# Two experts per indirect transfer, an expert stage in a three-step pipeline, value products two steps late

## The chip, the core and the metric

The kernel runs on one core of a Trainium2 chip, as a single program. The metric is the time of one execution on the device in microseconds (us). Five engines run side by side and are tied together by semaphores that are written out by hand: TensorE (PE, with its weight loads PEld), VectorE (DVE), ScalarE (ACT), GpSimd (POOL) and SyncE (SP, which here only issues transfers). No scheduler is involved: each engine executes its own list in the order in which the code wrote it.

## The reference, cut to what matters

The input `h` is 4 x 1024 tokens of width 128. Four residual blocks follow one another, each on a layer-normed input:

```python
x = L0_attn_h                                          # (4, 1024, 128)
x = x + _L0_attn_ref(_layernorm(x), Wqvk, Wo)          # causal softmax attention, 16 heads of width 8
x = x + _L0_ffn_ref(_layernorm(x), router_w, w_gate, w_up, w_down, ws_gate_up, ws_down)
x = x + _L1_attn_ref(_layernorm(x), Wq, Wk, Wv, Wo, Kq, Kk)   # linear attention, 16 heads of width 64
x = x + _L1_ffn_ref(_layernorm(x), U1, V1, b1, U2, V2, b2)    # low-rank gelu feed-forward
# the second block: 64 experts, 8 per token, at most 64 tokens per expert
    idx = jnp.where(pos < C, flat_e * C + pos, E * C)          # C = 64 slots, E = 64 experts
    xb = zeros(E * C + 1, 128).at[idx].set(x[tok])[:E * C].reshape(E, C, -1)
    h = silu(einsum('ecd,edf->ecf', xb, w_gate)) * einsum('ecd,edf->ecf', xb, w_up)   # F = 96
    y = einsum('ecf,efd->ecd', h, w_down).reshape(E * C, -1)
    routed = segment_sum(y[safe] * weight, tok)                # back to the tokens, summed
    return routed + (silu(x @ ws_g) * (x @ ws_u)) @ ws_down    # and a shared expert for every token
```

## The kernel before

The program is four blocks, one after another, with a barrier between them.

**Block 1, softmax attention** works batch by batch, in 4 groups of 4 heads. A group is walked in 12 steps, `GROUPS`: a step is one tile of 128 keys against a half of 512 queries, of which a diagonal tile needs 512, 384, 256 or 128. In a step `n` PE issues four score products (`scores`, L430, one per head, into three PSUM buffers), ACT takes their exponentials into `probs` (L514), and PE multiplies by the values (`weigh_group`, L445) what the step before left, so `probs` has two buffers. The sums of a finished half are copied out by DVE (`take_sums`, L685), turned by PE (`"out"`, L382) and scaled by DVE. Between these, `d_items` spreads the row maxima of the next group over the steps (`"max"`: PE L350, DVE L554), and on later batches the layer norms, projections, router and the picking of tokens. At the end `"slot"` turns the chosen tokens of each expert into a table `slot_row` of row numbers (DVE L677 to L679), one column per expert and one partition per slot.

**Block 2, the experts.** PE, ACT and DVE first run the shared expert. The 64 experts come in 16 groups of `EG = 4`, with `NB = 4` buffers. For each group POOL issues four indirect gathers (`gather`, L781; 64 rows of `x_rows` each, one expert each) and, when the group is done, four indirect transfers that add the 64 results of an expert to `y_sums[j]` (`add_to_tokens`, L793; four accumulators in DRAM, so that transfers of one group don't touch the same rows; each waits for the one of the group before in the same accumulator, `y_added[j]`). POOL's order is: add group n, gather group n + 4. PE, ACT and DVE go through rounds of four groups: all four are turned (PE L848, DVE copy L918), then all four get gate and up products (L854, L859, ACT Silu, DVE L922), then all four the down products (L866), which DVE multiplies by the gate (`ys`, L927). After each `ys` DVE raises `group_free` and `y_ready` (L930, L931), which POOL and SP wait for. SP loads the weights of group n + 4 then.

**Block 3, linear attention**, goes through 32 tiles of 128 tokens. A tile's four accumulator rows are loaded by SP (L1003) and added by POOL (`combine`, L1024 and L1025); DVE adds them to the residual (`rows_of`, L1286, into `xc`), copies that back (L1288) and takes its statistics (L1289). Features are scaled by POOL (`scale`, L1032) and clamped by DVE (L1327). A tile's projection on PE (L1114) comes in two parts, one behind the masked products (`atT`, L1350) and one behind the state update (L1375). The order of a tile's work on DVE ends with the residual add L1381 and goes on with `rows_of` of the tile three ahead.

**Block 4** is the feed-forward.

## Time and profile before

| | |
|---|---|
| runs | 2406.62, 2413.55, 2415.23 us; median 2413.55 |
| profiled execution | 2415.07 us, of which the span of instructions is 2412.6 |
| busy share | PE 75%, PEld 49%, DVE 66%, ACT 35%, POOL 21% |
| mean granted PE clock | 0.847 of 2.4 GHz |
| first gather of block 2 to the last add | 938.12 to 1201.86 us |
| block 3, first tile loop to its end | about 1300 to 2281 us |

In the timeline a row gives the start, the duration of the named work, the engine, the line, what it writes and reads, and in brackets how long the engine stood idle just before and which engine's work ended that. "issue" there is time in which the engine waited for nothing that the profile shows. Busy shares are means over four blocks with different limits, so the stage has to be looked at, not the share.

### The profile page before, as it was taken

Reading aid. Unit: us, or ns where it says so; the run is one execution under the profiler, and the core shown is the slowest. Engines: PE = TensorE matmul, PEld = TensorE weight load, DVE = VectorE, ACT = ScalarE, POOL = GpSimd, SP = SyncE. Lnnn points to the kernel's source line nnn. Section 1 sums busy time; section 2 is a strip of 40 time slices with the busy share of each in tenths; the row PEclk is TensorE's granted clock in tenths of the full one; section 3 lists DMA queues with packets and bytes.
Section 4 is the critical chain, followed back from the end, with each engine's and each line's share of the span. In section 5 each row is a group of like instructions: output and inputs, shape, how many; then the busy total and the mean of one; then the engine's idle time right before and its main releaser. Section 6 shows DMA issues by size and latency. Waiting matters only on the chain. (4 is left out here: it accounts for less than half of the span.)

```text
span 2412.6 us, 29277 instructions
## 1 busy us (share of the span) xinstructions
PE 1799.6 (75%) x11618; PEld 1177.0 (49%) x11618; DVE 1596.1 (66%) x2366; ACT 834.8 (35%) x1410; POOL 502.2 (21%) x281
## 2 busy tenths in 40 slices
PE   1788888988888874332235888888888888888778
PEld 1234333333333333332224777677776777777722
DVE  4667677566776635110047999999999999998432
ACT  0255543543454451000013444444444343343222
POOL 3000000000000002555522333323333333332100
PEclk9699887877797786555557999999999999999977
DMA  3416002100210002323110000000000000000000
GB/s 90 99 36 166 21 14 75 22 21 15 77 36 14 1 1 68 58 60 59 15 59 11 10 10 10 10 10 10 10 10 10 6 9 10 10 5 1 4 17 17
DMA packets 92611, 71.44 MB, mean 30 GB/s; under 512 B 27425, under 2 KB 84642, under 8 KB 90178
## 3 DMA queue, kind: packets, MB, share of 16 engines
q1 hardware_dynamic: 85314, 64.40, 10.3%
q0 software_dynamic: 7168, 5.25, 1.7%
q8 instruction: 90, 1.47, 0.3%
q14 instruction: 39, 0.32, 0.0%
HBM read 45.17 MB, written 24.30 MB: 29 GB/s over the span
## 5 line engine op out<-in xcount | busy, mean ns | idle before, releaser
L514 ACT ACTIVATE probs<-psS 128x512 f32<-128x512 f32 (+3 forms) x768 | 351.3, 492 | 416.4 <-PE psS L433 255.6
L554 DVE TENSOR_REDUCE row_max<-psD 128x1 f32<-128x128 f32 (+7 forms) x512 | 370.9, 754 | 184.9 <-PE psD L351 179.2
L1032 POOL TENSOR_TENSOR feat<-feat,den 128x2048 f32<-128x2048 f32 x64 | 231.8, 3622 | 683.6 <-DVE den L1321 683.6
L350 PE MATMUL psD<-k_stack,q_stack 72*128 72x512 bf16 (+3 forms) x768 | 251.1, 386 | 76.8 <-DVE row_max L554 50.1
L430 PE MATMUL psS<-q_stack,k_stack 73*128 73x512 bf16 (+3 forms) x768 | 272.4, 371 | 9.2 <-ACT probs L514 6.6
L781 POOL DMA_INDIRECT xs<-x_rows,slot_row x64 | 62.6, 978 | 932.6 <-PEq L822 913.4
L1162 PE MATMUL psD<-v,atT 128*128 128x128 f32 x1024 | 197.0, 285 | 49.5 <-DVEq L1313 46.7
L445 PE MATMUL psO<-probs,v_aug 128*32 128x512 f32 (+3 forms) x1536 | 195.8, 587 | 0.0
L1162 PEld LDWEIGHTS psD<-v,atT 128*128 128x128 f32 x1024 | 157.9, 198 | 70.0 <-DVEq L1313 52.4
L1165 PE MATMUL psD<-state,qfT 128*128 128x128 f32 x896 | 173.2, 275 | 0.0
L1213 ACT ACTIVATE feat<-feat 128x2048 f32<-128x2048 f32 x64 | 122.5, 1913 | 145.8 <-DVEq L1314 145.5
L350 PEld LDWEIGHTS psD<-k_stack,q_stack 72*128 72x128 bf16 x768 | 67.8, 108 | 192.9 <-DVE row_max L554 121.2
L1114 PE MATMUL psD<-wf,xnT 128*128 128x512 f32 x256 | 129.6, 631 | 42.0 <-DVE atT L1350 26.1
L430 PEld LDWEIGHTS psS<-q_stack,k_stack 73*128 73x128 bf16 x768 | 81.7, 107 | 151.9 <-ACT probs L514 71.8
L1320 DVE TENSOR_REDUCE den<-feat 128x32 f32<-128x2048 f32 x64 | 146.0, 2281 | 8.1 <-DVE feat L1312 8.1
L1218 ACT COPY v<-psS 128x512 f32<-128x512 f32 x64 | 37.5, 587 | 313.8 <-PE psS L1121 313.8
L1165 PEld LDWEIGHTS psD<-state,qfT 128*128 128x128 f32 x896 | 136.0, 192 | 0.0
L1175 PE MATMUL psD<-v,feat 128*128 128x128 f32 x1024 | 125.8, 282 | 12.8 <-DVE yh L1363 12.8
L1175 PEld LDWEIGHTS psD<-v,feat 128*128 128x128 f32 x1024 | 120.0, 196 | 20.3 <-DVE yh L1363 20.3
L1143 PE MATMUL psS<-identF,feat 128*128 128x128 f32 x1024 | 127.0, 283 | 2.9 <-DVE feat L1327 2.9
L351 PE MATMUL psD<-mask_qk,identB 128*128 128x128 bf16 x512 | 127.9, 250 | 0.0
L1327 DVE TENSOR_SCALAR feat<-feat 128x2048 f32<-128x2048 f32 x64 | 120.6, 1885 | 0.0
(194 smaller groups left out, 3038.0 us busy)
## 6 DMA issues: line engine op xcount, KB each, us to landing
q_stack<-q_parts SPq DMA_DIRECT2D x48, 192.0 KB
k_stack<-k_parts SPq DMA_DIRECT2D x48, 192.0 KB
y_sums<-xe SPq DMA_DIRECT2D x16, 512.0 KB, 5.4
rows<-y_sums SPq DMA_DIRECT2D x128, 64.0 KB, 1.9
q_parts<-parts SPq DMA_DIRECT2D x4, 768.0 KB, 3.7
k_parts<-parts SPq DMA_DIRECT2D x4, 768.0 KB, 3.5
x_rows<-xe SPq DMA_DIRECT2D x4, 768.0 KB, 3.8
wg<-in_L_ffn_w_gate SPq DMA_DIRECT2D x16, 192.0 KB, 3.9
```

Source lines behind the costliest of these rows:

```text
L350: nc.tensor.matmul(ps[:, k0:k1], q, k_stack[0:KROWS, hd, k0:k1], start=True, stop=k1 < w)
L351: d_give(nc.tensor.matmul(ps[:, w - P:w], identB[:], mask_qk[:], start=False, stop=True))
L430: last = nc.tensor.matmul(ps[:, 0:w], k_stack[:, hd, kt * P:(kt + 1) * P], q_stack[:, hd, q0:q0 + w], start=True, stop=not diag)
L445: last = nc.tensor.matmul(psO[j * VW:(j + 1) * VW, q0 - qh * HALF:HALF], v_aug[:, kt, g * HG + j, :], probs[:, n % 2, j, 0:w], start=kt == ...
L514: nc.scalar.activation(probs[:, n % 2, j, 0:w], psS[:, (S_.pos - 1) % 3, 0:w], ACT.Exp, scale=SCALE).then_inc(exp_done, 1)
L554: d_done(nc.vector.reduce_max(row_max[:, i:i + 1], ps[:, 0:(qt + 1) * P], AX))
L1032: nc.gpsimd.tensor_tensor(f, f, den[:, t % 2, s].unsqueeze(2).broadcast_to([P, 2 * H1, FD]), ALU.mult).then_inc(scaled, 1)
L1114: last = nc.tensor.matmul(ps[:, n * 512:(n + 1) * 512], xnT[:, (t % 2) * P:(t % 2 + 1) * P], wf[:, s, n * HH:(n + 1) * HH, :].rearrange("p ...
L1162: last = nc.tensor.matmul(ps[:, c:c + P], atT[:, hh, :], wide(v1[:, k], hh), start=True, stop=t == 0)
L1165: last = nc.tensor.matmul(ps[:, c:c + P], qfT[:, hh, :], wide(state[:, k], hh), start=False, stop=True)
L1175: last = nc.tensor.matmul(ps[:, c:c + P], feat[:, k, 1, hh].rearrange("p g f -> p (g f)"), wide(v1[:, k], hh), start=True, stop=True)
L1320: dep(nc.vector.reduce_sum(den[:, k, s], feat[:, k, s].rearrange("p h g f -> p (h g) f"), AX))
```

## The change

The value products of the softmax attention are issued two steps behind their scores (`LAG = 2`), with three buffers of `probs`; the copies and turns of the sums move by one step with them. In block 2 one indirect transfer moves two experts: 128 rows, the even expert in partitions 0 to 63 and the odd one in 64 to 127. `y_sums` becomes two accumulators with two sides each, so that the two experts of one transfer never add to the same row; `sum_row` holds the row numbers with the side. The rounds of four groups become a pipeline: pass n turns group n, does gate and up of group n - 1 and down of group n - 2. In block 3 the add to the residual moves from DVE to POOL, and `xc` and its copy are gone. `"slot"` takes eight small DVE operations in place of three.

```diff
+    LAG = 2
-    NACC = 4
+    NACC, SIDE = 2, T + CAP
-    y_sums = [nc.dram_tensor(f"y_sums{a}", (T + CAP, D), F32, kind="Internal").ap() for a in range(NACC)]
+    y_sums = [nc.dram_tensor(f"y_sums{a}", (2 * SIDE, D), F32, kind="Internal").ap() for a in range(NACC)]
-            probs = sb("probs", [P, 2, HG, HALF])
+            probs = sb("probs", [P, LAG + 1, HG, HALF])
...
-                if n == 1 and (g > 0 or not first):
+                if n == LAG and (g > 0 or not first):
                     items.append(("out", b, g - 1, NH - 1) if g > 0 else ("out", b - 1, NG - 1, NH - 1))
-                if n == FILL - 4:
+                if n == FILL - 3:
                     items.append(("out", b, g, 0))
...
-                                if n > 0:
-                                    weigh_group(b, g, n - 1)
+                                if n >= LAG:
+                                    weigh_group(b, g, n - LAG)
...
-                                if n == 0 and g > 0:
+                                if n == LAG - 1 and g > 0:
                                     take_sums(b, g - 1, len(GROUPS) - 1).then_inc(o_free, 1)
...
-                                if n == HALF // P:
-                                    take_sums(b, g, n - 1).then_inc(o_free, 1)
+                                if n == HALF // P + LAG - 1:
+                                    take_sums(b, g, n - LAG).then_inc(o_free, 1)
...
-                        for j in range(EG):
-                            e = n * EG + j
+                        for j in range(EG // 2):
+                            q = n * EG // 2 + j
                             nc.gpsimd.indirect_dma_start(
                                 out=xs[:, n % NB, j, :], out_offset=None, in_=x_rows,
-                                in_offset=bass.IndirectOffsetOnAxis(ap=slot_row[:, e:e + 1], axis=0),
+                                in_offset=bass.IndirectOffsetOnAxis(ap=slot_row[:, q:q + 1], axis=0),
...
                             if n > 0:
                                 pool.wait_ge(y_added[j], 16 * n)
                             nc.gpsimd.indirect_dma_start(
-                                out=y_sums[j], out_offset=bass.IndirectOffsetOnAxis(ap=slot_row[:, e:e + 1], axis=0),
-                                in_=ys[:, e, :], in_offset=None, bounds_check=T + CAP - 1, oob_is_err=True,
+                                out=y_sums[j], out_offset=bass.IndirectOffsetOnAxis(ap=sum_row[:, q:q + 1], axis=0),
+                                in_=ys[:, q, :], in_offset=None, bounds_check=2 * SIDE - 1, oob_is_err=True,
                                 compute_op=ALU.add).then_inc(y_added[j], 16)
...
-                    for i in range(ROUNDS):
-                        for k in range(NB):
-                            pe.wait_ge(group_in[k], 48 * i + 48)
+                    for n in range(NX + 2):
+                        if n < NX:
+                            k = n % NB
+                            pe.wait_ge(group_in[k], 48 * (n // NB) + 48)
+                            pe.wait_ge(rows_in[k], 8 * EG * (n // NB + 1))
...
+                        if 0 < n <= NX:
+                            k = (n - 1) % NB
+                            pe.wait_ge(m_free, base + moved_at(n - 1, 0) + 2)
...
+                        if n > 1:
+                            k = (n - 2) % NB
                             ps = m_take()
+                            pe.wait_ge(m_free, base + moved_at(n - 2, 1) + 2)
...
                         add_up(nc.gpsimd.tensor_tensor(rows[:, k, 0:2], rows[:, k, 0:2], rows[:, k, 2:4], ALU.add))
-                        nc.gpsimd.tensor_tensor(rows[:, k, 0], rows[:, k, 0], rows[:, k, 1], ALU.add).then_inc(combined, 1)
+                        add_up(nc.gpsimd.tensor_tensor(rows[:, k, 0], rows[:, k, 0], rows[:, k, 1], ALU.add))
+                        x = x_all[:, b * NT + t, :]
+                        add_up(nc.gpsimd.tensor_tensor(x, x, rows[:, k, 0], ALU.add))
+                        pool.sem_inc(rows_used, 1)
+                        pool.sem_inc(combined, 1)
...
-                        dep(nc.vector.tensor_tensor(xc[:], x_tile(b, t), rows[:, k, 0, :], ALU.add))
-                        dve.sem_inc(rows_used, 1)
-                        nc.vector.tensor_copy(x_tile(b, t), xc[:])
-                        dep(nc.vector.bn_stats(stat[:, k, :], xc[:]))
+                        dep(nc.vector.bn_stats(stat[:, k, :], x_tile(b, t)))
```

What stands in POOL's list in block 2, from the first gathers on, before:

```order
25 L781 DMA xs<-x_rows,slot_row 64x192 x16
26 L793 DMA y_sums<-ys,slot_row 4160x128 x4
27 L781 DMA xs<-x_rows,slot_row 64x192 x4
28 L793 DMA y_sums<-ys,slot_row 4160x128 x4
29 L781 DMA xs<-x_rows,slot_row 64x192 x4
```

and in the changed kernel:

```order
27 L796 DMA xs<-x_rows,slot_row 128x192 x8
28 L808 DMA y_sums<-ys,sum_row 8320x128 x2
29 L796 DMA xs<-x_rows,slot_row 128x192 x2
30 L808 DMA y_sums<-ys,sum_row 8320x128 x2
31 L796 DMA xs<-x_rows,slot_row 128x192 x2
```

The alternation is the same; each turn has two transfers of 128 rows in place of four of 64. What stands in PE's list in block 2 behind the loop of the shared expert, before:

```order
2785 L848 MATMUL psD<-identF,xs 128x64 x16
2786 L854 MATMUL psS<-xsT,wg 96x64 x4
2787 L859 MATMUL psD<-xsT,wu 96x64 x4
2788 L854 MATMUL psS<-xsT,wg 96x64 x4
2789 L859 MATMUL psD<-xsT,wu 96x64 x4
2790 L854 MATMUL psS<-xsT,wg 96x64 x4
2791 L859 MATMUL psD<-xsT,wu 96x64 x4
2792 L854 MATMUL psS<-xsT,wg 96x64 x4
2793 L859 MATMUL psD<-xsT,wu 96x64 x4
2794 L866 MATMUL psD<-wd,hid 64x128 x16
2795 L848 MATMUL psD<-identF,xs 128x64 x16
```

and in the changed kernel (`identF,xs` is the turn of a group, `wg` and `wu` gate and up, `wd` down):

```order
2785 L863 MATMUL psD<-identF,xs 128x128 x4
2786 L870 MATMUL psS<-xsT,wg 96x64 x4
2787 L875 MATMUL psD<-xsT,wu 96x64 x4
2788 L863 MATMUL psD<-identF,xs 128x128 x2
2789 L870 MATMUL psS<-xsT,wg 96x64 x4
2790 L875 MATMUL psD<-xsT,wu 96x64 x4
2791 L884 MATMUL psD<-wd,hid 64x128 x4
2792 L863 MATMUL psD<-identF,xs 128x128 x2
2793 L870 MATMUL psS<-xsT,wg 96x64 x4
2794 L875 MATMUL psD<-xsT,wu 96x64 x4
2795 L884 MATMUL psD<-wd,hid 64x128 x4
```

The first down products now stand behind three turned groups and two pairs of gate and up, not behind four of each, and every pass ends with the down products of one group. What stands in DVE's list in block 3 where one tile ends and the next begins, before:

```order
680 L1320 TENSOR_REDUCE den<-feat 128x32
681 L1321 RECIPROCAL den<-den 128x32
682 L1381 TENSOR_TENSOR x_all<-x_all,psO 128x128
683 L1286 TENSOR_TENSOR xc<-x_all,rows 128x128
684 L1288 COPY x_all<-xc 128x128
685 L1289 BN_STATS stat<-xc 128x6
686 L1291 BN_AGGR mv<-stat 128x2
```

and in the changed kernel:

```order
672 L1331 TENSOR_REDUCE den<-feat 128x32
673 L1332 RECIPROCAL den<-den 128x32
674 L1392 TENSOR_TENSOR x_all<-x_all,psO 128x128
675 L1300 BN_STATS stat<-x_all 128x6
676 L1302 BN_AGGR mv<-stat 128x2
```

The add of two SBUF operands and the copy are gone from DVE; they stand as one add behind the two of `combine` in POOL's list. In block 1 the copy of the sums moves one step within DVE's list; before, in the second group of the first batch (`row_max` the maxima, `stat` the next batch's norm):

```order
28 L554 TENSOR_REDUCE row_max<-psD 128x1 x3
29 L685 COPY o_sb<-psO 128x512
30 L561 RECIPROCAL rsum<-psD 128x16
31 L563 TENSOR_TENSOR wv<-psD,rsum 128x4x32
32 L554 TENSOR_REDUCE row_max<-psD 128x1 x14
33 L582 BN_STATS stat<-x_all 128x6 x8
34 L585 BN_AGGR mv<-stat 128x2 x8
35 L685 COPY o_sb<-psO 128x512
```

and in the changed kernel:

```order
28 L559 TENSOR_REDUCE row_max<-psD 128x1 x7
29 L694 COPY o_sb<-psO 128x512
30 L566 RECIPROCAL rsum<-psD 128x16
31 L568 TENSOR_TENSOR wv<-psD,rsum 128x4x32
32 L559 TENSOR_REDUCE row_max<-psD 128x1 x10
33 L587 BN_STATS stat<-x_all 128x6 x8
34 L590 BN_AGGR mv<-stat 128x2 x8
35 L559 TENSOR_REDUCE row_max<-psD 128x1 x4
36 L694 COPY o_sb<-psO 128x512
```

The first copy now stands behind seven maxima of its group, not three; the second has four maxima between the statistics and itself.

## Rows read from the trace of the kernel before

**Rows 1.** Windows of a round of block 2 and of block 3's tiles.

```profile
core 0: us, PE busy (x) PEld busy (x) DVE busy (x) ACT busy (x) POOL busy (x), PEclk, DMA share, GB/s
980.00:1045.00 65.00, 20.36 (x115) 19.29 (x114) 6.11 (x12) 1.52 (x4) 38.40 (x32) 0.53 0.29 57
1303.00:2216.00 913.00, 788.83 (x5634) 665.46 (x5634) 831.59 (x928) 372.52 (x492) 295.65 (x114) 0.99 0.03 8
```

**Rows 2.** Lines: POOL's transfers (xcount | busy us, mean ns | idle before, releaser).

```profile
L781 POOL DMA_INDIRECT xs<-x_rows,slot_row x64 | 62.6, 978 | 932.6 <-PEq L822 913.4 <-issue 16.8 <-DMA y_sums<-ys,slot_row 2.4
L793 POOL DMA_INDIRECT y_sums<-ys,slot_row x64 | 90.7, 1417 | 91.3 <-DVEq L931 73.0 <-issue 18.0 <-DVEq L930 0.3
```

**Rows 3.** Timeline of block 2: first turn, one round, the end.

```profile
963.40 0.46 PE L848 MATMUL psD<-identF,xs 64*128 64x64 f32 x4
...
1003.34 0.96 POOL L781 DMA_INDIRECT xs<-x_rows,slot_row  x1 [0.30 <-issue]
...
1005.90 0.66 PE L848 MATMUL psD<-identF,xs 64*128 64x64 f32 x4 [11.34 <-issue]
...
1031.11 1.54 PE L854 MATMUL psS<-xsT,wg 128*96 128x64 f32 x8 [0.52 <-DVE xsT L918]
...
1041.54 7.08 PE L866 MATMUL psD<-wd,hid 96*64 96x128 f32 x32
...
1045.19 1.44 POOL L793 DMA_INDIRECT y_sums<-ys,slot_row  x1 [16.83 <-DVEq L931]
...
1200.46 1.40 POOL L793 DMA_INDIRECT y_sums<-ys,slot_row  x1 [0.30 <-issue]
...
1214.33 0.20 POOL L1008 MEMSET atT<- 128x128 f32 x1 [12.46 <-POOLq L762]
```

**Rows 4.** Transfers of block 2: median us from issue to landing.

```profile
xs<-x_rows,slot_row POOLq DMA_INDIRECT x64, 2.5
y_sums<-ys,slot_row POOLq DMA_INDIRECT x64, 3.0
```

**Rows 5.** Timeline: the last operation of `"slot"`.

```profile
936.48 0.19 DVE L679 TENSOR_SCALAR slot_row<-row_f 64x64 int32<-64x64 f32 x1
```

**Rows 6.** Lines: the residual add on DVE, all 32 tiles.

```profile
L1286 DVE TENSOR_TENSOR xc<-x_all,rows 128x128 f32<-128x128 f32 x32 | 101.8, 3180 | 4.1
```

**Rows 7.** Timeline of block 3: one tile's turn, POOL, DVE and PE.

```profile
1821.65 1.40 POOL L1025 TENSOR_TENSOR rows<-rows 128x128 f32<-128x128 f32 x1
...
1823.68 1.23 DVE L1308 TENSOR_REDUCE ext<-psD 128x16 f32<-128x1024 f32 x1 [0.34 <-PE psD L1114]
...
1831.42 3.62 POOL L1032 TENSOR_TENSOR feat<-feat,den 128x2048 f32<-128x2048 f32 x1 [8.37 <-DVE den L1321]
...
1831.63 3.56 DVE L1286 TENSOR_TENSOR xc<-x_all,rows 128x128 f32<-128x128 f32 x1
...
1837.34 1.96 PE L1114 MATMUL psD<-wf,xnT 128*128 128x512 f32 x4 [0.92 <-DVE atT L1350]
```

**Rows 8.** Waits of PE, whole span (us in total, times, longest).

```profile
PE psD L1114 <- DVE atT L1350: 26.1, 28, 1.3
```

**Rows 9.** Timeline of block 3's first three tiles, DVE and POOL.

```profile
1260.62 2.23 DVE L1320 TENSOR_REDUCE den<-feat 128x32 f32<-128x2048 f32 x1
...
1260.78 7.24 POOL L1032 TENSOR_TENSOR feat<-feat,den 128x2048 f32<-128x2048 f32 x2 [16.04 <-DVE den L1321]
1263.15 1.40 DVE L1286 TENSOR_TENSOR xc<-x_all,rows 128x128 f32<-128x128 f32 x1
1264.70 3.41 DVE L1288 COPY x_all<-xc 128x128 f32<-128x128 f32 x1
...
1287.07 3.49 DVE L1288 COPY x_all<-xc 128x128 f32<-128x128 f32 x1
```

**Rows 10.** Lines: PE's value products and the turn of their sums.

```profile
L445 PE MATMUL psO<-probs,v_aug 128*32 128x512 f32 (+3 forms) x1536 | 195.8, 587 | 0.0
L382 PE MATMUL psD<-identF,o_sb 128*128 128x128 f32 x128 | 26.1, 340 | 37.2 <-DVE o_sb L685 33.7 <-DVE v_aug L689 3.5
```

**Rows 11.** Timeline of block 1, PE: the turn of the sums at its shortest and longest.

```profile
138.72 0.63 PE L382 MATMUL psD<-identF,o_sb 128*128 128x128 f32 x4 [0.58 <-DVE o_sb L685]
155.44 1.08 PE L382 MATMUL psD<-identF,o_sb 128*128 128x128 f32 x4 [3.15 <-DVE o_sb L685]
```

More of the change, by code:

```diff
@@ L402, in item @@
                             ps = d_take()
-                            d_give(nc.tensor.transpose(ps[0:CAP, 0:E], slot_key[:], identF[0:E, 0:E]))
+                            for m in range(2):
+                                last = nc.tensor.matmul(ps[m * CAP:(m + 1) * CAP, 0:E], slot_key[:], identF[0:E, 0:E], start=True, stop=True)
+                            d_give(last)
                         elif kind == "xT+":
@@ L757, in build, with moved_at @@
             y_ready, y_added = sem("y_ready"), [sem(f"y_added{a}") for a in range(NACC)]
-            ROUNDS = E // EG // NB
             SH_ROUNDS = T // CH // 2
-            M_SH, M_EX = 4, 3 * NB
+            M_SH = 4
+            NX = E // EG
+            def moved_at(n, what):
+                steps = [(i - w, w) for i in range(NX + 2) for w in range(3) if 0 <= i - w < NX]
+                return steps.index((n, what)) + 1
             with nc.Block() as block:
@@ L766, in _ @@
                     sp.dma_start(wsd[:], ws_down).then_inc(ws_in, 16)
-                    for n in range(ROUNDS * NB):
+                    for n in range(NX):
                         k, e = n % NB, slice(n * EG, (n + 1) * EG)
@@ L881, in _ @@
                         G_.leave(SH_ROUNDS, 2)
-                    for i in range(ROUNDS):
-                        G_.enter(0, NB)
-                        for k in range(NB):
-                            act.wait_ge(g_full, G_.step())
-                            nc.scalar.activation(act_g[:, k], psS[0:F, (G_.n - 1) % 2, 0:GROUP_SLOTS], ACT.Silu
-                                                 ).then_inc(g_free, 1)
-                        G_.leave(1, NB)
+                    for n in range(NX):
+                        act.wait_ge(g_full, G_.step())
+                        nc.scalar.activation(act_g[:, n % NB], psS[0:F, (G_.n - 1) % 2, 0:GROUP_SLOTS], ACT.Silu
+                                             ).then_inc(g_free, 1)
                 @block.vector
@@ L955, in build @@
             upper = sb("upper", [P, P])
-            rows = sb("rows", [P, 2, NACC, D])
-            xc = sb("xc", [P, D])
+            rows = sb("rows", [P, 2, 2 * NACC, D])
             ext = sb("ext", [P, 2, 2, H1])
@@ L1001, in _ @@
                             sp.wait_ge(rows_used, n - 1)
-                        for a in range(NACC):
-                            sp.dma_start(rows[:, n % 2, a, :], y_sums[a][n * P:(n + 1) * P, :]).then_inc(gathered[n % 2], 16)
+                        for a in range(2 * NACC):
+                            first_row = a % 2 * SIDE + n * P
+                            sp.dma_start(rows[:, n % 2, a, :], y_sums[a // 2][first_row:first_row + P, :]
+                                         ).then_inc(gathered[n % 2], 16)
                 @block.gpsimd
```

118 lines of the change are left out of this document (59 added, 59 removed).

## The prediction

> **What bounds the kernel now.** I read the windows first, one per stage, because the busy shares of the page are means over four blocks. The reader is to see two stages in which different engines are short. In a round of block 2 (65 us for four groups) POOL is busy for 38.4 us and PE for 20.4, at a granted clock of 0.53, close to the lower level of 1.2 GHz; no engine is full [rows 1]. The lines and the timeline say why: POOL alternates between gathers of 0.98 us and adds of 1.42, each with an idle 0.30 in front, and then stands for 16.8 us until DVE hands over the first results of the next round [rows 2, 3]. So a round is POOL's issue of 16 gathers and 16 adds (16 x 1.28 + 16 x 1.72 = 48 us) plus one trip through PE and DVE (17 us), one after the other. In block 3 the picture is another: DVE is busy for 832 of 913 us, PE for 789, and PE's clock is 0.99 [rows 1]. Block 1 I read by the lines of its value products, which show no idle time of PE in front of them, and of the turn of their sums, which does [rows 10].
>
> **Block 2, the price of a transfer of 128 rows.** No row has one. Below, it costs POOL what 64 rows cost (0.98 and 1.42); above, twice that (1.96 and 2.84), since nothing is done in it more than once per row. Gather and add have the same count of rows and differ by 0.44 us, so a part of the price does follow what is done for each row; I therefore take the middle, 1.47 and 2.13. A POOL turn for a group (two adds, two gathers, four gaps of 0.30) is then 2 x 2.43 + 2 x 1.77 = 8.4 us; at the lower bound 6.0, at the upper 10.8, against 12.0 now. The Trainium skill speaks for the lower bound: the page DMA: Bandwidth & Descriptors, section Anatomy of one DMA (SWDGE path), says of descriptor generation that "You can emit a lot of descriptors before the incremental cost shows up". By that sentence the turn would be the 6.0 us of the lower bound.
>
> **Block 2, the trip that can't be hidden.** Add n follows pass n + 2 of PE, and that pass begins with the turn of group n + 2, whose rows must have come. From the end of a gather (1003.34 + 0.96) to the turn it takes 1.6 us now; I add 0.3 for twice the rows (estimated: the landing of 2.5 us has little in it that could double). Then the turn 0.66, one pair of gate and up 2.6 (four pairs fill 1031.11 to 1041.54), and from the start of the down products to the add 3.65 (1041.54 to 1045.19), with 0.1 for the second DVE operation: 9.0 us in all [rows 3, 4]. Beside it POOL issues only add n - 1 and gather n + 3, one turn. Two groups therefore take a turn plus 9.0 us or two turns, whichever is longer: per group (8.4 + 9.0) / 2 = 8.7 us; at the lower price (6.0 + 9.0) / 2 = 7.5, at the upper 10.8, where POOL alone decides. The weights hide: SP is released with the results, and these rows are asked for only after the add that follows.
>
> **Block 2, the sum.** The shared expert ends as now. Its handover is later by about 1.1 us: five more small DVE operations at 0.19 or a little more and one more product [rows 5]. The first turn is then at 964.5 (963.40 now). To the first add it is three turns and two pairs (7.2 us), the 3.65 and about 0.5 for a copy in between: 975.8. Twelve periods of 8.7 bring the thirteenth add to 1080.2; the last four groups have no gathers behind them and take 4 x 2 x 2.43 = 19.4 plus a wait of 3.5 for their pass, which ends the adds at 1103. Before, the last add ended at 1201.86 [rows 3]. The gain is 99 us; at the lower price the same sum ends at 1082 (119 us), at the upper at 1130.5 (71 us). The 12.5 us from the last add to block 3 I keep [rows 3].
>
> **Block 3.** The add on DVE costs 101.8 us in 32 tiles, but this isn't work: it starts 0.2 us after POOL's scaling and ends with it (1831.63 + 3.56 against 1831.42 + 3.62) [rows 6, 7]. Taking it off frees 3.6 us of DVE per tile, and I don't count that as gain. What waits behind it is PE's next projection, and that wait is 0.92 us in the tile shown, 26.1 us in all, in 28 tiles; earlier PE is busy with the masked products, so DVE would only wait for PE [rows 7, 8]. I take 26. The first three tiles have no PE to hide behind: 4.9 us of add and copy in the second (1263.15 to 1268.1) are on DVE's chain and go; of the copy of 3.49 in the third I take 2, since the POOL operation that held it must be over before the clamp that follows [rows 9]. Together 33 us, with bounds of 5 (only the second tile) and 60 (twice the listed waits, if the earlier statistics shorten others too). The add on POOL costs POOL under 1.4 us a tile, beside 8.4 us in which it stands idle [rows 7]. The statistics that now come first read one operand; a reduction of one operand ran at 2.23 us inside a POOL operation and wasn't held [rows 9], so they don't inherit the wait.
>
> **Block 1.** I cost the late value products at nothing. A product of step n - 1 needs that step's exponentials, and the fourth score product of step n, which stands ahead of it on PE, already waits for an exponential of step n itself, since there are three score buffers. ACT needs a probability buffer that was read two steps back before and three steps back now, in both cases in the pass just behind it. So there is no wait to remove, and the row has 0.0 us of idle time [rows 10]. What moves is the copy of the sums in DVE's list. The turn on PE waits 33.7 us for it in 29 places, at best 0.58 us [rows 10, 11]. Where a batch's statistics stood ahead of it (3.15) and where a picking step did, it now goes first; but one copy per group now stands behind four large maxima where it stood behind three small ones. If every wait fell to its best the gain would be 33.7 - 29 x 0.58 = 17 us; if sixteen copies went from 0.58 to 2.0, half way to the longest, the loss would be 23. I take 0.
>
> **The sum.** The profiled execution took 2415.1 us, 1.5 above the median of the runs. 2415.1 - 99 - 33 + 0 = 2283, and 2282 on the scale of the median.
>
> **Rivals.**
> - The price of a transfer stays that of 64 rows. For: POOL's spans differ little from one transfer to the next and each has a fixed gap in front. Against: the adds cost half as much again as the gathers. Then the trip of 9.0 us bounds the groups: 2415 - 119 - 33 = 2263. If PE, busier, were granted 2.4 GHz there, the trip falls to about 6.5 and the period to 6.3: another 15 us, 2248. This is the time by the skill's sentence above too.
> - The price doubles. For: the difference of gather and add. Then POOL is full in block 2 and 2415 - 71 - 33 = 2311.
> - The add on POOL holds DVE's clamp. For: POOL's second add and the clamp already meet (1.40 us) [rows 7], and a third operation lengthens that stretch; against: DVE is then at L1308, from PSUM, at 1823.68. If 28 tiles lost 1.4 us the 33 would be gone: about 2320. The Trainium skill (SBUF, State Buffer, section Who interferes with whom) says that whichever of two such operations issues first gets the shared ports and the other "fully blocks"; the pair in rows 7 agrees, with 3.56 against 3.62 us.
> - It ends slower: the adds wait for each other. There are two accumulators now, and each add waits until the add of the group before has landed in the same one. Now 3.0 us from issue to landing lie in 12 us [rows 4]. This decides if an add of 128 rows takes longer than a period of 8.7 us to land, and the kernel is slower once it takes more than 17 us (132 us of gain over 16 groups is 8.2 more for each). Against: 3.0 us would have to grow almost sixfold. At 20 us: about 2465.
> - The change of block 1 doesn't stay neutral: 2266 or 2306 by its bounds.
>
> **How the numbers follow.** Forecast (middle price) 0.38; price once 0.30; price twice 0.22; the clamp held 0.04; adds late 0.06, half of it slower than before. Block 1's bounds lie over all of these. The likeliest gives 2282, by itself 2262 to 2304. The first three cases together, with their spread cut at both ends, give 2238 to 2330. About 0.5% (12 us) is what a measurement of this kernel can tell from no change: faster 0.94, same 0.02, slower 0.04.
>
> **What would show it.** In block 2: spans of the 128-row transfers between 1.0 and 2.0 (gathers) and 1.4 and 2.8 (adds), one period of 7.5 to 10.8 per group, POOL's wait for DVE down from 17 us per round to a few us per pair of groups, the first add near 976 and the last near 1103. In block 3: no wait of PE's L1114 projection for `atT`, DVE's share falling below PE's, tiles shorter by 0.9 us. In block 1: the same length within 20 us. The forecast is wrong if the period comes from the adds' landing, if DVE's statistics or clamps show durations of over 3 us, or if block 1 moves by more than its bounds, which would most likely be PE's granted clock going another way.

## The result and the profile after

The changed kernel took 2322.0 us (median of 4 runs, 2318.2 to 2327.0) against 2413.7 for the kernel before (4 runs): a ratio of 0.963, 95% interval 0.960 to 0.965. The forecast was 2282, its range 2238 to 2330. The profiled execution of after took 2318.2 us with a span of 2316.5.

Three cuts of the span show where the time went: the first gather (block 2 begins), the memset of `atT` on POOL (block 3 begins), the end.

| | to the first gather | first gather to block 3 | block 3 to the end | span |
|---|---|---|---|---|
| before | 938.1 | 276.2 | 1198.3 | 2412.6 |
| after | 1001.5 | 146.7 | 1168.4 | 2316.5 |
| difference | +63.4 | -129.5 | -29.9 | -96.1 |

Block 2 gave more than forecast, blocks 3 and 4 together about as much, and block 1, at which the forecast put nothing, took half of block 2's gain away.

**Block 2.** First the timeline of after (start, duration, engine, line; in brackets the idle time before and what ended it): first gather, first add, a stretch of the steady part, last add, start of block 3.

```profile
1001.48 1.24 POOL L796 DMA_INDIRECT xs<-x_rows,slot_row  x1 [976.53 <-PEq L837]
...
1034.27 1.61 POOL L808 DMA_INDIRECT y_sums<-ys,sum_row  x1 [22.24 <-DVEq L947]
...
1062.96 1.61 POOL L808 DMA_INDIRECT y_sums<-ys,sum_row  x1 [1.80 <-DVEq L947]
...
1069.51 1.61 POOL L808 DMA_INDIRECT y_sums<-ys,sum_row  x1 [0.30 <-issue]
...
1071.81 0.66 PE L863 MATMUL psD<-identF,xs 128*128 128x128 f32 x2 [4.78 <-issue]
...
1077.90 1.61 POOL L808 DMA_INDIRECT y_sums<-ys,sum_row  x1 [2.15 <-DVEq L947]
...
1139.09 1.54 POOL L808 DMA_INDIRECT y_sums<-ys,sum_row  x1 [0.30 <-issue]
...
1148.13 0.20 POOL L1018 MEMSET atT<- 128x128 f32 x1 [7.50 <-POOLq L777]
```

The 17 us in which POOL stood once per round [rows 3] are gone. Two groups take 14.94 us (1062.96 to 1077.90), 7.5 each: one add has its results waiting, the next stands for 2 us. From the last add to block 3 it is 7.5 us, where 12.46 stood [rows 3].

The lines of after, POOL's transfers, then PE's value products and the turn of their sums (count | busy, mean ns | idle before):

```profile
L796 POOL DMA_INDIRECT xs<-x_rows,slot_row x32 | 34.2, 1068 | 986.0 <-PEq L837 976.5 <-issue 6.7 <-DMA y_sums<-ys,sum_row 2.4
L808 POOL DMA_INDIRECT y_sums<-ys,sum_row x32 | 50.6, 1583 | 44.9 <-DVEq L947 35.3 <-issue 7.4 <-DMA y_sums<-ys,sum_row 2.2
L449 PE MATMUL psO<-probs,v_aug 128*32 128x512 f32 (+3 forms) x1536 | 216.4, 646 | 0.0
L384 PE MATMUL psD<-identF,o_sb 128*128 128x128 f32 x128 | 31.1, 391 | 30.6 <-DVE o_sb L694 24.8 <-DVE v_aug L698 5.8
```

A transfer of 128 rows costs POOL 1.07 and 1.58 us where 64 rows cost 0.98 and 1.42 [rows 2]: 9 and 12% more for twice the rows. The turn's wait for the copied sums did not grow; it fell from 33.7 to 24.8 us [rows 10]. But the records of the value products take 646 ns each instead of 587, the same 1536 of them. The landing of the transfers (median us from issue):

```profile
xs<-x_rows,slot_row POOLq DMA_INDIRECT x32, 3.1
y_sums<-ys,sum_row POOLq DMA_INDIRECT x32, 3.3
```

2.5 and 3.0 before [rows 4]; of POOL's idle time ahead of the adds 2.2 us in all were ended by a landing.

**Block 3.** Windows in the layout of [rows 1]: ten groups of block 2 in after, then block 3's loop of tiles from its first masked products' `atT` to its last residual add, of before and of after.

```profile
1048.34:1123.41 75.07, 42.57 (x262) 37.71 (x263) 16.89 (x40) 3.79 (x10) 53.28 (x40) 0.50 0.57 123
```

```profile
1303.69:2281.04 977.35, 845.93 (x6101) 718.23 (x6099) 867.85 (x974) 387.87 (x518) 306.52 (x117) 0.99 0.03 8
```

```profile
1232.93:2179.22 946.29, 839.83 (x6101) 716.50 (x6099) 770.93 (x918) 387.90 (x518) 319.18 (x145) 0.99 0.03 8
```

The loop is 31.1 us shorter. DVE is now below PE in it (771 us of DVE to 840 of PE, where it was 868 to 846), and PE's waits no longer contain the projection's wait for `atT` [rows 8]. The idle time has changed sides: DVE now waits for PE's products (21.0 us in 8 places before), and the projection only for DVE's `state`, as long as before. Waits of after (total, times, longest):

```profile
DVE atT L1361 <- PE psD L1165: 104.2, 64, 7.0
...
PE psD L1128 <- DVE state L1386: 14.6, 26, 0.6
```

**Block 1.** One wide window over block 1, first of before, then of after (busy time and count of PE, PEld, DVE, ACT, POOL, then PE's granted clock, where 1.00 is 2.4 GHz and 0.50 is 1.2):

```profile
100.00:930.00 830.00, 680.86 (x4442) 296.70 (x4440) 545.71 (x1037) 370.65 (x788) 0.00 (x0) 0.83 0.15 38
```

```profile
100.00:930.00 830.00, 745.48 (x4247) 319.83 (x4249) 517.54 (x947) 355.20 (x751) 0.00 (x0) 0.71 0.14 37
```

PE is busier and does less: 4247 products in 745 us against 4442 in 681, at 0.71 instead of 0.83. (The counts are records of the trace.) The same two windows, each up to its kernel's own first gather, hold the same work:

```profile
100.00:938.12 838.12, 681.17 (x4443) 296.83 (x4441) 551.09 (x1062) 371.49 (x789) 0.00 (x0) 0.82 0.15 38
```

```profile
100.00:1001.48 901.48, 773.90 (x4443) 334.66 (x4441) 553.75 (x1067) 373.86 (x788) 0.00 (x0) 0.71 0.14 35
```

For the same 4443 records PE is busy 92.7 us longer, and its idle time fell from 157 to 128 us; together these are the 63 us. Four windows of 1 us of after at one fall of the clock, and behind them two windows around it:

```profile
476.00:477.00 1.00, 1.00 (x14) 0.45 (x13) 1.00 (x2) 0.49 (x1) 0.00 (x0) 1.00 0.60 123
477.00:478.00 1.00, 0.27 (x2) 0.03 (x2) 1.00 (x2) 0.38 (x1) 0.00 (x0) 1.00 0.83 180
478.00:479.00 1.00, 0.41 (x2) 0.44 (x3) 0.44 (x1) 0.00 (x0) 0.00 (x0) 0.60 0.50 98
479.00:480.00 1.00, 1.00 (x7) 0.82 (x6) 0.26 (x1) 0.00 (x0) 0.00 (x0) 0.50 0.09 16
...
463.00:477.00 14.00, 13.37 (x115) 5.50 (x114) 6.68 (x11) 8.74 (x22) 0.00 (x0) 1.00 0.30 66
480.00:511.00 31.00, 30.06 (x131) 11.40 (x129) 16.56 (x25) 11.79 (x23) 0.00 (x0) 0.50 0.00 1
```

In the middle of this fall PE stands still at a turn. The timeline of the same place: the four large maxima of the step, the copy behind them, the turn that waited 1.32 us for it.

```profile
474.55 3.30 DVE L559 TENSOR_REDUCE row_max<-psD 128x1 f32<-128x512 f32 x4 [0.89 <-PE psD L353]
...
477.76 0.68 DVE L694 COPY o_sb<-psO 128x512 f32<-128x512 f32 x1
...
478.59 1.09 PE L384 MATMUL psD<-identF,o_sb 128*128 128x128 f32 x4 [1.32 <-DVE o_sb L694]
```

Then PE runs for 31 us at the lower level, 97% busy, 4.2 products per us where it did 8.2. In such a stretch PE itself is nearly full. This gives the theory **A1** to test: the turn's standing still, placed behind four large maxima, brings the clock down. Its rivals: block 1's loss comes from the other two parts (**N**), or from another property of the new order on PE than this wait (**A2**). A third came with the later runs: any added work of PE keeps the clock up, wherever it stands (**A3**).

### The profile page after: what moved, and what is told of

It is laid out like the page before. It is cut to its first block and busy times, and to the rows that moved or that the text cites. A ratio compares the mean times of both kernels' runs of the same rounds, so it can differ in the third digit from the quotient of the medians.

```text
span 2316.5 us, 29112 instructions
## 1 busy us (share of the span) xinstructions
PE 1876.9 (81%) x11589; PEld 1196.9 (52%) x11589; DVE 1501.5 (65%) x2323; ACT 836.8 (36%) x1410; POOL 448.3 (19%) x250
## 3 DMA queue, kind: packets, MB, share of 16 engines
q8 instruction: 90, 1.47, 0.3%
## 5 line engine op out<-in xcount | busy, mean ns | idle before, releaser
L352 PE MATMUL psD<-k_stack,q_stack 72*128 72x512 bf16 (+3 forms) x768 | 292.0, 444 | 51.3 <-DVE row_max L559 20.6
L434 PE MATMUL psS<-q_stack,k_stack 73*128 73x512 bf16 (+3 forms) x768 | 304.3, 412 | 10.6 <-ACT probs L519 8.0
L796 POOL DMA_INDIRECT xs<-x_rows,slot_row x32 | 34.2, 1068 | 986.0 <-PEq L837 976.5
L449 PE MATMUL psO<-probs,v_aug 128*32 128x512 f32 (+3 forms) x1536 | 216.4, 646 | 0.0
L434 PEld LDWEIGHTS psS<-q_stack,k_stack 73*128 73x128 bf16 x768 | 88.3, 116 | 204.5 <-issue 111.7
L352 PEld LDWEIGHTS psD<-k_stack,q_stack 72*128 72x128 bf16 x768 | 82.8, 122 | 135.1 <-DVE row_max L559 66.1
L1331 DVE TENSOR_REDUCE den<-feat 128x32 f32<-128x2048 f32 x64 | 146.0, 2282 | 8.4 <-DVE feat L1323 8.4
L1361 DVE TENSOR_TENSOR atT<-psD,upper 128x1024 f32<-128x1024 f32 x64 | 78.4, 1225 | 104.2 <-PE psD L1165 104.2
L353 PE MATMUL psD<-mask_qk,identB 128*128 128x128 bf16 x512 | 141.4, 276 | 0.0
```

What stands on the lines that cost most here:

```text
L352: nc.tensor.matmul(ps[:, k0:k1], q, k_stack[0:KROWS, hd, k0:k1], start=True, stop=k1 < w)
L353: d_give(nc.tensor.matmul(ps[:, w - P:w], identB[:], mask_qk[:], start=False, stop=True))
L434: last = nc.tensor.matmul(ps[:, 0:w], k_stack[:, hd, kt * P:(kt + 1) * P], q_stack[:, hd, q0:q0 + w], start=True, stop=not diag)
L449: last = nc.tensor.matmul(psO[j * VW:(j + 1) * VW, q0 - qh * HALF:HALF], v_aug[:, kt, g * HG + j, :], probs[:, n % (LAG + 1), j, 0:w], sta ...
L1331: dep(nc.vector.reduce_sum(den[:, k, s], feat[:, k, s].rearrange("p h g f -> p (h g) f"), AX))
```

## The experiments

Each is compared with runs of the kernel before on the same chip. "Block 1" below is the time to the first gather in the profile (938.1 before, 1001.5 after), "clock" the granted clock in 100:930 (where block 1 ends before 930, this takes in the start of block 2).

### Which part lost the 63 us

First the kernel before with the late value products alone (`LAG` two, three buffers).

> The kernel before with the late value products alone (two steps late, three buffers of probabilities); blocks 2 to 4 as before. Theory A, the lost 63 us belong to this part: the first gather of block 2 starts near 1000 us instead of 938, the span is 2412.6 + 63 = about 2476 and the ratio about 1.026, with PE's granted clock in 100:930 near 0.71 as in the changed kernel. Rival N, the 63 us come from something that the two other parts put into block 1 (the larger sums cleared at the start, the slot operations) or from the layout of the whole program: block 1 ends near 938 and the ratio is 1.00.

Measured: 2486.9 us, ratio 1.029 (1.021 to 1.037); block 1 1005.3, clock 0.70. Alone, this part makes the kernel slower by 3%. Then the changed kernel without it:

```diff
-    LAG = 2
+    LAG = 1
...
-                if n == FILL - 3:
+                if n == FILL - 4:
```

> The changed kernel with the value products one step late and two buffers again, paired transfers and pipelined expert stage kept. Theory A: block 1 ends near 938 us as before, blocks 2 to 4 keep what they gave (130 + 30 us), so the span is 2412.6 - 160 = about 2253 and the ratio about 0.934. Rival N: block 1 keeps its 63 us and the time stays at about 2320, ratio 0.96.

Measured: 2263.2 us, ratio 0.935 (0.928 to 0.943); block 1 950.6, clock 0.81. N falls; the two runs agree on the part. (The 12 us between 950.6 and 938.1 lie within the kernel before's own scatter: its runs on these chips go from 2402 us at a mean clock of 0.852 to 2445 at 0.832.)

### The place of the turn

In the changed kernel the turn `("out", ...)` moves behind the step's maxima in the list that PE and DVE share:

```diff
-                if n == LAG and (g > 0 or not first):
-                    items.append(("out", b, g - 1, NH - 1) if g > 0 else ("out", b - 1, NG - 1, NH - 1))
-                if n == FILL - 3:
-                    items.append(("out", b, g, 0))
                 if g + 1 < NG or not last:
...
                         items.append(("row", b2, g2, 0))
+                if n == LAG and (g > 0 or not first):
+                    items.append(("out", b, g - 1, NH - 1) if g > 0 else ("out", b - 1, NG - 1, NH - 1))
+                if n == FILL - 3:
+                    items.append(("out", b, g, 0))
```

> The changed kernel, value products two steps late as in it, with one thing moved: in the two steps where the sums are turned (the transposes of the copied sums), the turn stands behind the step's maxima in the common list of PE and DVE instead of ahead of them, so that PE reaches it later and DVE has had the time of the maxima for the copy. Theory A1, PE's clock falls because PE stalls about 1.3 us at the turn, behind a copy that stands behind four large maxima: the stall goes, the clock stays up, block 1 ends near 938 and the ratio is about 0.934 (2253 us). Rival A2, the clock falls for another reason of the late products (the order of wide score products and of value products on PE): the stall goes but block 1 still ends near 1000, ratio about 0.96.

Measured: 2211.7 us, ratio 0.916 (0.909 to 0.922); block 1 899.1. The line of the turn and the window up to the first gather of this run:

```profile
L384 PE MATMUL psD<-identF,o_sb 128*128 128x128 f32 x128 | 25.8, 338 | 2.8 <-DVE o_sb L694 2.1
```

```profile
100.00:899.06 799.06, 662.14 (x4444) 295.56 (x4441) 546.37 (x1067) 368.37 (x788) 0.00 (x0) 0.84 0.15 39
```

The wait is down from 24.8 to 2.1 us, the clock up from 0.71 to 0.84, block 1 102 us shorter. The 23 us of the wait are not what was won: PE's idle time up to the first gather is 137 us where the changed kernel had 128, since its waits for `row_max` grew from 20.6 to 60.3 us in the whole run. What fell is PE's busy time for the same work, from 774 to 662 us, at the higher clock. The same move with the value products one step late, as before:

> The value products one step late (as before), paired transfers and pipelined experts kept, and the turn of the sums behind the step's maxima. Theory A1: the turn's wait of 0.6 to 3.1 us goes here too; the clock fell in part of the groups of before as well (0.85 in 100:870), so block 1 ends somewhat ahead of 938, by up to 20 to 40 us, ratio 0.92 to 0.934. Rival A2: the place of the turn is nothing to the clock, the time is that of the version with the turn ahead, ratio about 0.934.

Measured: 2206.8 us, ratio 0.913 (0.906 to 0.919); block 1 897.2. This is the fastest median of the study, not separable from the version just above. So once the turn stands behind the maxima, the lateness of the products is worth nothing either way, as the prediction argued for the products themselves; and the move gives some 50 us (950.6 to 897.2) in the order of before too. With only the first of a group's two turns moved:

> The changed kernel with only the first of a group's two turns (step 2) moved behind its step's maxima; the second (step 6) stays ahead of them. If each turn's wait costs alike, half of the 110 us that moving both gave comes back: about 2267 us, ratio 0.937, clock in 100:930 about 0.78. If one wait is enough to bring the clock down in a group, nearly nothing comes back: about 2310, ratio 0.955. If the first one alone was to blame: about 2215, ratio 0.916.

Measured: 2225.3 us, ratio 0.923 (0.918 to 0.928); block 1 911.6, clock 0.83, 13.3 us of wait left. The first turn, in step 2, carries 90 of the 102 us (97 of 110 by the medians), with 11.5 of the 22.7 us of wait that both give up. What a turn's place costs does not go by the length of its wait.

### Filling PE's wait with useless work

Two products are added ahead of the turn's own wait; the transposes overwrite their result.

```diff
                             ps = d_take()
+                            for _ in range(2):
+                                nc.tensor.matmul(ps[:, 0:HALF], identF[:], rank[:], start=True, stop=True)
                             pe.wait_ge(o_free, b * (NG * NH) + NH * g + i + 2)
```

> The changed kernel with the turn where it has it, and ahead of each of the 32 turns two products more on PE (128x128 by 128x512, f32), whose result the transposes overwrite; such a product takes about 0.62 us (mean of 256 of them in block 3), so PE has about 1.2 us of work where it waits 0.9 us on average for the copied sums. This adds 32 x 1.2 = 40 us of PE work, of which the 25 us of the present wait are hidden. Theory A1, PE's standing still at the turn brings the clock down: the clock in 100:930 rises from 0.71 to about 0.84, block 1 ends 80 us earlier less some 15 us of added work, so about 2255 us, ratio 0.935. Rival A2, the clock follows from the order of the work and not from this wait: the clock stays near 0.71 and the time is 2322 + 15 = about 2337, ratio 0.97.

Measured: 2224.9 us, ratio 0.917 (0.911 to 0.923); block 1 905.2. The lines of the added products and of the turn, and the wide window:

```profile
L383 PE MATMUL psD<-rank,identF 128*128 128x512 f32 x128 | 75.2, 719 | 0.0
L386 PE MATMUL psD<-identF,o_sb 128*128 128x128 f32 x128 | 20.4, 284 | 0.2
```

```profile
100.00:930.00 830.00, 697.39 (x4658) 314.39 (x4656) 555.71 (x1081) 377.37 (x799) 8.41 (x8) 0.91 0.16 42
```

PE has 75 us more to do (the expectation said 40: one f32 product stands as two records in the trace, 128 for 64) and the kernel is 97 us faster than the changed one by the medians (ratios to before 0.917 and 0.963). Up to the first gather PE is busy for 674 us, the added work included, where the changed kernel had 774. So the time was the clock's, not the work's. But this run fits two readings: the standing still is gone, or PE has more to do. The next run separates them: the same products behind the turn, ahead of the step's next maximum (`i` 7 and 21 of a group).

> The changed kernel with the same added work as in the version that filled the turn (two products of 128x128 by 128x512, f32, 32 times, their result overwritten), but behind the turn, ahead of the next maximum's products, so that PE still stands still at the turn for the copied sums. Theory A1, it is this standing still that brings the clock down: the clock in 100:930 stays near 0.71 and the added 40 us of work come on top, 2322 + 40 = about 2360, ratio 0.975. Rival A3, any work that PE gets in this part of a group keeps the clock up, wherever it stands: clock near 0.91 and a time near 2225, ratio 0.917.

Measured: 2281.0 us, ratio 0.947 (0.941 to 0.953); block 1 956.5.

```profile
L352 PE MATMUL psD<-rank,identF 128*128 128x512 f32 x128 | 85.1, 801 | 0.1
L387 PE MATMUL psD<-identF,o_sb 128*128 128x128 f32 x128 | 25.2, 330 | 32.5 <-DVE o_sb L697 26.7 <-DVE v_aug L701 5.8
```

```profile
100.00:930.00 830.00, 691.47 (x4572) 310.81 (x4570) 526.97 (x1007) 369.99 (x794) 0.00 (x0) 0.90 0.15 38
```

The wait is still there (26.7 us), and the clock is 0.90. **A1 in its strict form falls**: the standing still at the turn is not enough to bring the clock down. A3 holds for the clock (0.90 as against 0.91), not for the time: 56 us longer than with the work inside the wait. Of the 51 us that block 1 lost against it, 33 are idle time of PE, the wait at the turn among it, and 19 its busy time.

What tells the changed kernel from the one before is how long the clock stays down, and not how often it falls. In windows of 1 us from 100 to 850 the clock is below 0.75, half way between its two levels, for 255 us in before, in 29 stretches, two of them of 20 us or more; for 432 us in after, in only 22 stretches, nine of them that long; for 136 us here, in 24 stretches, none that long. In after it fell within 3 us of 13 of the 14 turns that waited 1.3 us or more; here of 5 of the same 14. With both turns moved, where the turns wait 2.1 us in all, it still fell 25 times, for 206 us together. The same work where there is no wait to fill, in the version with both turns moved:

> The version with both turns behind the maxima (2212 us), with the two products added ahead of each turn: there is next to no wait for them to cover (2.1 us in all). Theory A1: what is left of the clock's falls there comes from other waits (60 us for row_max), so the added work does little for the clock and costs up to 40 us: 2212 to 2250, ratio 0.917 to 0.93. Rival A3, any added PE work keeps the clock up: clock from 0.84 to 0.91 or more, time 2180 to 2205, ratio under 0.91.

Measured: 2267.2 us, ratio 0.940 (0.936 to 0.944); block 1 953.7, clock 0.88. The clock rises by 0.04, and the added 90 us of work cost 55. And in the kernel before:

> The kernel before, with the two products added ahead of each turn, where PE waits 33.7 us in all for the copied sums. Theory A1: these waits bring the clock down in the kernel before too (0.83 in 100:930), and filling them gives more than the added work costs; block 1 then ends some 30 us ahead of 938, ratio about 0.987. Rival: the clock of before falls at other waits (50 us for row_max); the added 40 us less the hidden 30 come on top, ratio about 1.005.

Measured: 2392.6 us (9 runs), ratio 0.991 (0.988 to 0.994); block 1 915.8, clock 0.89. In all four runs with added work the clock is 0.88 to 0.91. The work paid in three of them, also where the wait hid none of it (2281.0 us against 2322.0); it cost time in the one where the clock stood at 0.84 without it and no wait was left to fill.

### The parts of blocks 2 and 3

These three start from the version with both turns moved (2211.7 us; its first gather to block 3 takes 147.4 us). First, each transfer split in two of 64 rows, the pipeline kept:

```diff
-                            nc.gpsimd.indirect_dma_start(
-                                out=xs[:, n % NB, j, :], out_offset=None, in_=x_rows,
-                                in_offset=bass.IndirectOffsetOnAxis(ap=slot_row[:, q:q + 1], axis=0),
+                            for m in range(2):
+                                part = slice(m * CAP, (m + 1) * CAP)
+                                nc.gpsimd.indirect_dma_start(
+                                    out=xs[part, n % NB, j, :], out_offset=None, in_=x_rows,
+                                    in_offset=bass.IndirectOffsetOnAxis(ap=slots[m][:, q:q + 1], axis=0),
```

(the adds likewise).

> The version with the turn behind the maxima, with the pipelined expert stage and the paired layout kept, but each transfer split in two of 64 rows (four gathers and four adds a group, as before). POOL's own work for a group is then 4 x 0.98 + 4 x 1.42 = 9.6 us and 8 x 0.27 = 2.2 us between them, 11.8 us against the 7.5 us of the paired one, so theory (POOL bounds the pipelined stage and the pairing halves its work): block 2's groups come every 11.8 to 12.1 us, 16 x 4.4 = 70 us more, about 2282 us, ratio 0.947. Rival: the pipeline alone gives block 2's gain because another engine's chain sets 7.5 us; then under 15 us more, ratio under 0.922.

Measured: 2278.6 us, ratio 0.939 (0.933 to 0.945); block 2 217.3 us, 70 more, as the theory had it. POOL's transfers:

```profile
L814 POOL DMA_INDIRECT y_sums<-ys,sum_row x64 | 90.7, 1417 | 32.4 <-issue 18.4 <-DVEq L953 12.8 <-DMA y_sums<-ys,sum_row 0.9
L800 POOL DMA_INDIRECT xs<-x_rows,slot_row x64 | 62.5, 977 | 879.6 <-PEq L843 860.4 <-issue 15.5 <-DVEq L953 2.4
```

The 12.8 us that POOL waits for DVE are the wait for the first add alone; after it POOL hardly waits for anyone. Second, pairs kept, the stage in rounds of four groups again:

```diff
+            STEPS = [(i * NB + k, w) for i in range(NX // NB) for w in range(3) for k in range(NB)]
...
-                    for n in range(NX + 2):
-                        if n < NX:
+                    for n, w in [(m + w, w) for m, w in STEPS]:
+                        if w == 0:
```

> The version with the turn behind the maxima, pairs kept, but the expert stage in rounds of four groups again (all transposes, then all first products, then all second products of four groups). A round of before took 65 us, in which POOL worked 16 x (0.98 + 1.42) = 38.3 us; with pairs it works 8 x (1.07 + 1.58) = 21.2 us, so a round takes about 65 - 17 = 48 us if the rest of the round stays, four of them 192 us against 120 to 130 in the pipelined form. Theory: 60 to 70 us more, about 2275 us, ratio 0.944. Rival (the adds of a round hide behind the next round's work once they are few): under 25 us more, ratio under 0.926.

Measured: 2246.5 us, ratio 0.925 (0.919 to 0.931); block 2 184.1 us, 37 more: between theory and rival. A round takes 41.5 us, not 48. The first adds of its four rounds:

```profile
930.66 1.61 POOL L808 DMA_INDIRECT y_sums<-ys,sum_row  x1 [25.70 <-DVEq L947]
...
972.16 1.61 POOL L808 DMA_INDIRECT y_sums<-ys,sum_row  x1 [15.59 <-DVEq L947]
...
1013.63 1.61 POOL L808 DMA_INDIRECT y_sums<-ys,sum_row  x1 [15.48 <-DVEq L947]
...
1055.04 1.62 POOL L808 DMA_INDIRECT y_sums<-ys,sum_row  x1 [15.47 <-DVEq L947]
```

The wait per round is 15.5 us instead of 16.8, and the gaps between transfers halve in number too, which my 48 left in. So of block 2's 129.5 us the pipeline alone gives 59 (276.2 to 217.3), the pairs alone 92 (276.2 to 184.1); they overlap by some 22. Third, block 3's add back on DVE:

```diff
+                        dep(nc.vector.tensor_tensor(xc[:], x_tile(b, t), rows[:, k, 0, :], ALU.add))
+                        dve.sem_inc(rows_used, 1)
+                        nc.vector.tensor_copy(x_tile(b, t), xc[:])
-                        dep(nc.vector.bn_stats(stat[:, k, :], x_tile(b, t)))
+                        dep(nc.vector.bn_stats(stat[:, k, :], xc[:]))
```

(POOL's add of the residual goes, and the normalization reads `xc` again.)

> The version with the turn behind the maxima (2211.7 us), in which one piece of block 3 is put back as it was before: VectorE adds the gathered sums to the tokens' rows and copies them, GpSimd adds only the two sums. Theory: the waits of the projection for atT come back (26 us in block 3) with the two operations on VectorE, so block 3 gives back its 30 us and the time is about 2241, ratio 0.928; blocks 1 and 2 stay. Rival: block 3's gain lies in two gathered sums instead of four and in earlier gathers; then the time stays at 2212 to 2218, ratio 0.916.

Measured: 2247.1 us, ratio 0.925 (0.918 to 0.931); block 3 to the end 1202.1 us against 1167.6, 34.5 more. The add and the wait of the projection are back as in [rows 6, 8]; first the line of the add, then the wait:

```profile
L1297 DVE TENSOR_TENSOR xc<-x_all,rows 128x128 f32<-128x128 f32 x32 | 101.8, 3180 | 4.2
```

```profile
PE psD L1125 <- DVE atT L1361: 25.8, 28, 0.9
```

The whole gain of block 3 is this one move. The rival of fewer gathered sums has nothing left to explain, and nothing to stand on: both kernels load four rows of sums per tile.

## Why the prediction was right and where it was wrong

The sum by its own terms, against the profiled 2318: 2283, less 30.5 because block 2 gave 129.5 and not 99, plus 63.4 for block 1, plus 3.1 because blocks 3 and 4 gave 29.9 and not 33: 2319. The time lies in the range, but outside the likeliest case's own 2262 to 2304. That it lies in the range is partly luck: two errors of opposite sign met, 63 us of loss left out for block 1 and 30 us of gain left out for block 2.

- **Block 1: the step that failed is "I take 0", and its bounds.** The working took the change as one of waits, and the turn's wait did stay inside the 17 us of gain that it allowed: it went from 33.7 to 24.8 us. (Its best wait of 0.58 us was misread: the shortest in before is 0.36, at 291.49, by which the same bound would be 23.) The bounds of -17 to +23 held only the waits' own price. What moved was the rate at which PE works: 0.71 instead of 0.83, 92.7 us more of busy time for the same work. The prediction names this way of being wrong ("PE's granted clock going another way") and gives it neither a price nor a chance. A price could have been taken from the window of before: 681 us of PE work at 0.83 would be, at the 0.71 that was measured later, 681 x 0.83 / 0.71 = 796 us, an estimate of up to 115 us more, of which PE's idle time takes a part. The order it distrusted, the copy "behind four large maxima", is where the loss begins: with the turn moved out of that place the loss is gone and 39 us more (1001.5, 938.1, 899.1).
- **Block 2, the price of 128 rows: mis-sized.** The middle, 1.47 and 2.13, against 1.07 and 1.58 measured. The argument from the 0.44 us between gather and add failed: that difference belongs to the kind of transfer and hardly to its rows. The lower bound (0.98 and 1.42) is close; the case that came true is the rival "price once", given 0.30 against the forecast's 0.38. The trace agrees here with the sentence that the prediction quotes from the Trainium skill, page DMA: Bandwidth & Descriptors, section Anatomy of one DMA (SWDGE path): 64 rows more added 0.09 and 0.17 us.
- **Block 2, the trip: right.** With the low price the prediction gives a turn of 6.0 us beside a trip of 9.0, two groups in 15.0; measured 14.94, in the forecast's pattern of one add that waits and one that doesn't. From the add at 1062.96 to the end of the second gather it is 6.25 us, and from there to the add at 1077.90 8.69. Inside the trip two small errors cancel: the turn of the rows comes 2.6 us after the gather (1.9 forecast), the add 3.0 us after the start of the down products (3.75).
- **Block 2, the ends: mis-sized.** From first gather to first add it is 32.8 us where the working has 37.7 (938.1 to 975.8), and the 12.5 us behind the last add, which the prediction keeps, became 7.5. The first is again the clock: PE's first passes ran at 2.4 GHz (granted 1.00 from 1027.26 to 1034.27), 7.0 us from the first turn to the first add, where the working takes 11.3 from rows nearer the lower level. Together with the low price's 119 us these give 129. The tail goes by the number of transfers: 12.5 us in the two kernels with 64 adds (before, and split transfers), 7.5 in those with 32.
- **Block 3: right in mechanism, near in size, with one miss in the first tiles.** 33 forecast; block 3 itself gave 35.6, 31.1 in its loop (26 forecast) and 4.6 ahead of it (7 forecast), and 34.5 when the move is undone alone. The table's 29.9 holds 5.7 us more for block 4 (137.3 against 131.6 from the last residual add on), which the change does not touch: two other kernels with blocks 2 to 4 of before (late products alone, added work) take 136.9 there. DVE fell below PE. The statistics that now come first (290 ns) do not inherit the hold, but in the second and third tile the normalization behind them does, with 3.78 and 2.73 us instead of 0.35; it ends with POOL's scaling, as the add did in [rows 7]:

```profile
1194.09 7.19 POOL L1046 TENSOR_TENSOR feat<-feat,den 128x2048 f32<-128x2048 f32 x2 [27.70 <-DVE den L1332]
...
1197.59 3.78 DVE L1308 TENSOR_SCALAR xn<-x_all,mv,rstd 128x128 f32<-128x128 f32 x1
```

- **Rivals.** The adds do not wait for each other: they land in 3.3 us, in a period of 7.5. The clamp is not held (1889 ns, 1885 before). PE was not granted 2.4 GHz in block 2 but for its first passes (0.50 over ten groups).

**What stays open.** Shown is that the late products with the turn ahead of the maxima lose their time through the clock, that the turn's place decides it, mostly the first turn's, and that added PE work brings the clock back wherever it was put. Not shown is which property of the order keeps the clock at its lower level for so long: not the total wait (before waits longer at a higher clock), and not the wait at the turn by itself (26.7 us of it at 0.90). Nor is it shown what ends such a stretch: from 480 to 511 PE was 97% busy and stayed at the lower level.

## What to carry to other kernels

In a stage where PE stands at both clock levels, price a reordering twice: by its waits, and by what the stage would take if the granted clock went 0.1 either way; no list of waits shows the second. An item that needs another engine's result goes behind the independent items of its step, not ahead of them (here 102 us of block 1, and 53 in the order of before). Where an engine issues many small transfers, first ask whether one issue can carry more rows: here twice the rows cost 9 to 12% more, and the issuing engine's idle time then sets what a pipeline can still give.

## What the hardware showed unexpectedly

- 64 useless products, 75 us of PE work, made the changed kernel faster (ratio to before 0.917 instead of 0.963), with the clock going from 0.71 to 0.91 in block 1.
- Runs of one and the same kernel go with the clock: before took 2402 us at a mean of 0.852 on one chip and 2445 at 0.832 on another.
- The changed kernel's clock falls less often in block 1 than that of before (22 stretches against 29) and stays down longer (432 us against 255 of 750), once for 31 us with PE 97% busy.
- A gather of 128 rows costs POOL 1.07 us and an add 1.58, against 0.98 and 1.42 for 64 rows; the landing went from 2.5 to 3.1 and from 3.0 to 3.3 us.
